# Gated edges of a graph network: where the gate steps of the previous step stand among the sums of the current one

**Trace summary.** The page is one execution under the profiler, slowest core; times in us unless marked ns, Lnnn a source line. Parts: engine busy times, 40 slices in busy tenths (PEclk is TensorE's granted clock), DMA queues, the critical chain, the costliest instruction groups (busy, mean ns, idle before and its releaser), DMA issues. The chain is left out here.

```text
span 3497.8 us, 68976 instructions
## 1 busy us (share of the span) xinstructions
PE 2746.3 (79%) x22364; PEld 2531.4 (72%) x22365; DVE 1741.6 (50%) x3385; ACT 1325.7 (38%) x2639; POOL 915.9 (26%) x1152
## 2 busy tenths in 40 slices
PE   4989898867999995577776677676677659868999
PEld 3888888867999994466665666666666647657989
DVE  7777777765443434444434444433444452345455
ACT  2444444431333331243433343333343422205767
POOL 1111111100000001355555555555555520000000
PEclk7999999987999997555555555555555558887989
DMA  2333332310000002333333333333333334008362
GB/s 75 91 91 93 90 93 88 99 58 16 2 2 2 2 2 70 115 95 95 95 91 91 91 95 95 91 92 91 93 93 95 92 91 188 1 26 337 110 224 92
DMA packets 224868, 301.88 MB, mean 86 GB/s; under 512 B 104275, under 2 KB 190550, under 8 KB 219318
## 3 DMA queue, kind: packets, MB, share of 16 engines
q1 hardware_dynamic: 185814, 219.65, 19.3%
q0 software_dynamic: 38880, 79.68, 8.7%
HBM read 227.18 MB, written 72.03 MB: 86 GB/s over the span
## 5 line engine op out<-in xcount | busy, mean ns | idle before, releaser
L1066 POOL DMA_INDIRECT layer_R<-source_terms,layer_srcs x810 | 783.1, 967 | 683.1 <-DVE layer_zp L1109 398.2
L1239 PE MATMUL layer_zp<-layer_Wa,layer_at 64*128 64x192 f32 x1620 | 567.2, 537 | 178.4 <-issue 99.1
L521 PE MATMUL build_win<-build_M,build_S 128*128 128x200 bf16 x6400 | 602.4, 255 | 112.1 <-DVE build_M L444 66.2
L521 PEld LDWEIGHTS build_win<-build_M,build_S 128*128 128x128 bf16 x6400 | 559.1, 100 | 150.3 <-issue 89.2
L1239 PEld LDWEIGHTS layer_zp<-layer_Wa,layer_at 64*128 64x128 f32 x1620 | 499.0, 329 | 197.0 <-issue 112.5
L764 PE MATMUL layer_acc<-layer_U,graph_CT 128*128 128x192 f16 x6250 | 519.0, 247 | 21.2 <-DVEq L693 21.2
L764 PEld LDWEIGHTS layer_acc<-layer_U,graph_CT 128*128 128x128 f16 x6250 | 517.0, 98 | 23.0 <-issue 21.3
L1263 PE MATMUL layer_acc<-layer_hot,layer_G 128*98 128x32 f32 x1644 | 292.6, 349 | 269.7 <-DVE layer_G L1120 269.7
L1263 PEld LDWEIGHTS layer_acc<-layer_hot,layer_G 128*98 128x98 f32 x1644 | 287.2, 288 | 293.2 <-issue 292.6
L1197 ACT ACTIVATE layer_y<-layer_zp 128x1152 f32<-128x1152 f32 x135 | 152.7, 1131 | 804.0 <-DVE layer_zp L1109 716.5
L1109 DVE TENSOR_TENSOR layer_zp<-layer_zp,layer_R 128x1152 f32<-128x1152 f32 x135 | 184.5, 1367 | 292.4 <-issue 272.8
(11 more groups left out here) (252 smaller groups left out, 2862.0 us busy)
## 6 DMA issues: line engine op xcount, KB each, us to landing
layer_ring<-W_blocks SPq DMA_DIRECT2D x41, 1600.0 KB, 7.8
W_blocks<-build_Wwin SPq DMA_DIRECT2D x400, 100.0 KB, 1.7
layer_at<-in_attr SPq DMA_DIRECT2D x135, 192.0 KB
C_blocks<-build_Cblk SPq DMA_DIRECT2D x25, 800.0 KB, 3.4
layer_C<-C_blocks SPq DMA_DIRECT2D x25, 800.0 KB, 21.9
layer_rows<-target_rows SPq DMA_DIRECT2D x135, 144.0 KB
layer_R<-source_terms,layer_srcs POOLq DMA_INDIRECT x810
layer_Qs<-target_terms SPq DMA_DIRECT2D x135, 36.0 KB
```

The source lines that it names most:

```text
L521: mm = pe.matmul(out, S[:, b, part, 2 * i + u, :, :].rearrange("p a z -> p (a z)"), M[:, i % 2, u, :, :].rearrange("p a z -> p (a z)"), st ...
L1066: nc.gpsimd.indirect_dma_start(R[:, h, u, :], None, P_d, bass.IndirectOffsetOnAxis(ap=srcs[:, s * SE + u:s * SE + u + 1], axis=0)).then_in ...
L1239: mm = pe.matmul(out[u], at[:, h, u * P:(u + 1) * P], Wa[:, :], start=(u % 2 == 0), stop=False, skip_group_check=True)
```

**Old kernel.**

| | before |
|---|---|
| time, median of 3 runs (lowest to highest) | 3491.32 us (3491.19 to 3497.85) |
| the profiled execution's own time | 3499.55 us |
| its span in the profile | 3497.8 us |
| granted TensorE clock, mean over the span | 0.739 of full speed |
| busy, share of the span: PE, DVE, ACT, POOL | 79%, 50%, 38%, 26% |
| DVE idle ahead of L1130 over the whole span | 502.8 us |

**Reference program.**

```python
concat = jnp.concatenate([h[src], h[dst], edge_attr], axis=-1)
gates = jax.nn.sigmoid(concat @ W_e + b_e)
messages = jax.nn.softplus(concat @ W_n + b_n)
gated = gates * messages
h_new = jax.ops.segment_sum(gated, dst, num_segments=n)
...
return h + h_new / edge_count
```

**Patch.** On DVE the gate steps of step s-1 stand ahead of the sum of step s, and no longer behind it and behind the one-hot rows of step s+1. On ACT the exponential that makes the gate of step s-1 stands ahead of the magnitudes of step s, and no longer behind them. No instruction is added or removed, and sizes and buffers stay as they were.

```diff
             def step(h, s, turn, last):
                 gated(h, s - 2)
                 more_turned(h, s)
+                logs(1 - h, s - 1)
                 add(h, s, turn)
                 if not last:
                     turned(1 - h, s + 1, turn + h)
-                logs(1 - h, s - 1)
                 accumulate(h, s - 2)
                 onehots(h, s)
...
             def step(h, s):
+                gates(1 - h, s - 1)
                 magnitude(h, s)
-                gates(1 - h, s - 1)
                 softplus(h, s)
```

**Effect.** Change in run time: +1.4%.

| | before | after |
|---|---|---|
| time, median (lowest to highest) | 3494.26 us (3485.57 to 3501.11) | 3546.68 us (3519.79 to 3554.80) |
| ratio, 95% interval | | 1.0136 (1.0108 to 1.0164) |
| span of the profiled execution | 3497.8 us | 3547.0 us |
| from the first to the last sum of the edge stage (L1109) | 1399.1 us | 1440.2 us |
| DVE idle ahead of L1130, whole span | 502.8 us | 668.3 us |

The change made the kernel 1.36% slower, 52 us. Of the 49 us between the two spans, 41 us lie in the edge stage, between its first and its last sum.

What follows compares the result with a forecast made beforehand. DVE was taken to bound the edge stage; 1.0 + 1.4 less about 0.8 us gives 1.6 us a turn, times 67 turns 107 us, so 3385 us was expected, range 3355 to 3480 us.

Steps and rivals of the forecast that it cites:

- The idle time has a fixed length and begins when DVE gets there.: Edge stage, DVE ahead of L1130: about 7.6 us idle per turn, so a shorter way to its next beginning shortens the turn.
- The releaser "remote": DVE's wait ahead of L1130: the prediction read it as released by no engine of the kernel.
- PE starts 1.0 us earlier, and the second gate steps run while PE multiplies.: Edge stage: PE starts when its aggregation ends, about 1.0 us earlier; second gate steps leave DVE's way, about 1.4 us less.
- The first sum comes about 1.3 us later.: Edge stage, DVE: gate steps ahead of the first sum delay it about 1.3 us, and ACT's logarithm with it.
- the time that ACT saves: ACT, edge stage: about 1 us, as the exponential of the gate no longer stands between its steps.
- half a microsecond of waiting ahead of the second sum: DVE, edge stage: the second sum waits about half a microsecond for gate steps.
- 0.8 us of loss in its sum: Edge stage, per turn: about 0.8 us taken off the gains of 1.0 and 1.4 us.
- The other side: Edge stage: idle time moves between gate steps and sum, holding PE back; about 0.8 us longer a turn, 3545 us; slower 0.13.
- nothing would change if the end of the idle time were tied to something else: DVE's idle time: if its end is not tied to DVE's arrival, the gain goes into waiting; same 0.11.

**Why the prediction was wrong.**

**The cause of the slowdown.** In the traces of the comparison a turn of two steps is a ring: the first sum on DVE releases POOL's gathers; PE's semaphore increments reach DVE only after the twelve gathers of both steps (in 57 of 57 turns before and 51 of 55 after); then DVE accumulates (L1130), makes the one-hot rows and the gated messages, and comes to the next first sum. The change put the two gate steps (0.76 and 0.75 us) into the last part, ahead of the sum that starts the gathers. From the end of DVE's long idle time to that sum it took 1.97 us before and 3.13 us after; the turn went from 21.15 to 22.11 us. These are medians: 0.96 us times 67 turns is 64 us, while the edge stage grew by 41 us (four of the 55 turns took only 19.04 us) and the kernel by 52 us (3494.26 to 3546.68 us). With the new order in the first step of each turn alone the kernel was 3.46% slower than the kernel before on the same chip; in the second step alone there was no difference (ratio 1.0025, 0.9992 to 1.0057). So the first step's order carries the loss. The loss is greater there than in the comparison for another reason. The later trace of the kernel before (on another chip, where it takes 3371 us for 3378 us) gets its increment while gathers are still under way, in 60 of 63 turns of 18.99 us. With the new order in the first step alone, or in both steps, most turns get it only after the last gather (50 and 45 of 58, 21.31 us each); the few with an early increment take 18.89 us, no longer than in the kernel before. What decides which kind of turn comes is not shown.

**"The idle time has a fixed length and begins when DVE gets there."** This premise, that whatever brings DVE sooner to its idle time ahead of the accumulation shortens the turn, is the step that failed. DVE came to it earlier, as forecast: its work from the end of one idle time to the beginning of the next fell from 13.4 to 11.1 us (21.15 less 7.78; 22.11 less 11.02). But the idle time grew from 7.78 to 11.02 us, because its end does not hang on DVE. In the comparison it ends 2.0 to 2.5 us after the last of twelve gathers (1.97 us before, 2.52 after); with three of the six gathers of each step left out of the changed kernel it fell to 0.3 us and the kernel took 3041.68 us. The releaser "remote" in the waits was a sign of that: the profile found no engine at work that ended the wait.

**"PE starts 1.0 us earlier, and the second gate steps run while PE multiplies."** Both happened. The second sum came 6.28 us after the first, for 8.38 before. It bought 0.2 us, since twelve gathers of 1.25 us each stand between the first sum and the end of the wait: nearly all of the 2.1 us went into more waiting.

**"The first sum comes about 1.3 us later."** The size was about right (1.16 us), the place wrong. The prediction set it against the time that ACT saves and left half a microsecond of waiting ahead of the second sum, 0.8 us of loss in its sum; it is the only term of the sum that lies on the ring, and counts in full. The waiting itself was mis-sized, too: the second gate steps waited 2.16 us for ACT's logarithm. That did not lengthen the turn, as the second sum still came 2.1 us earlier.

**The other side.** The forecast named a slower end at 3545 us, by idle time that moves to a place between gate steps and sum. The time was nearly met (3546.68 us), by luck: the idle time stayed ahead of the accumulation. The remark that nothing would change if the end of the idle time were tied to something else was half right: the gain did go into waiting, but the delay of the sum that starts the gathers was overlooked.

**Open.** What makes PE's increments late is not shown, nor what lets them through: the end of the gathers is not the rule, since in the later trace of the kernel before they came with gathers under way in 60 of 63 turns. With four steps in PE's loop in place of two the changed kernel took 3355.16 us (one execution), the increments came with gathers under way in 63 of 63 turns, and the wait still came in nearly every second step, 5.0 us long for 9.3 us in the changed kernel. So the jump back does not start it; why the longer loop shortens it is open. Nor is it shown why the new order in the second step alone costs nothing: its one trace, of the longest execution, has the long wait ahead of the second sum, with the gate steps behind it. Whether three buffers for the gathered rows would break the ring was not tried.

**What to carry to other kernels.**

Before an idle time is taken as a fixed cost, find the event that ends it and what that event follows from turn to turn; if it follows another engine's train of work, shortening the way to it gains nothing, and whatever delays the start of that train is paid in full. When two steps share a loop body, cost a reordering in each of them apart: here the new order in one step of the two made the kernel 3.46% slower, and in the other it made no difference (ratio 1.0025). And look at single turns and not only at their median: here one kernel has turns of two kinds, 19 and 21 to 22 us long.

**What the runs showed of the hardware that was not expected.**

- A PE increment came 8.8 us (before) and 10.8 us (after) after the end that the profile gives for its matmul, while later matmuls ran on; the three increments that were due (aggregation, attribute products, target products) then came within 0.2 us, at 2018.69, 2018.82 and 2018.89. With three of the six gathers of each step left out DVE started 0.14 us after the matmuls' end.
- In the changed kernel the addition of SyncE's loop took 0.70 us (median of 41), for 0.037 us with half of the gathers left out. In the kernel before it took 0.005 us, and another register instruction of the same line 0.70 us. PE and SyncE being slowed by one and the same thing is a guess.
- One and the same kernel, the one before, took 3494 us in the comparison and 3378 and 3371 us on two chips later, all of the difference in this stage (1399.1 and 1277.4 us): turns of 21.15 us, with the increment after the last gather, in the one, and of 18.99 us, with gathers still under way, in the other. The chip of the comparison is not on record, so that the chips differ is not shown.
